# Joined decay products, separate PSUM banks for two score streams, a new instruction order, and half of a broadcast issued by ScalarE's queue

**Profiler page.** One profiled execution on the slowest core, in us unless ns is written; L12 is line 12 of the kernel. 1 busy time (PEld: TensorE's weight loads), 2 busy tenths in 40 slices (PEclk: granted clock), 3 DMA queues, 4 the chain that ended last, 5 costly groups with the idle time before them and its releaser, 6 DMA issues. The chain is left out here.

```text
span 238.2 us, 4546 instructions; the slowest of 8 cores (235.3 to 238.2 us)
## 1 busy us (share of the span) xinstructions
PE 190.1 (80%) x1276; PEld 165.1 (69%) x1276; DVE 146.0 (61%) x616; ACT 117.4 (49%) x317; POOL 128.3 (54%) x245
## 2 busy tenths in 40 slices
PE   1358888899839939755268579999999999999993
PEld 1258786799739809631166255999989899989993
DVE  5382346433386995789867886648999944425122
ACT  2277968653515403100002033369758975996551
POOL 6001678899995986899799689480222200000000
PEclk9999799999976995999758956999999999999999
DMA  5599201746421454360505340750500000000000
GB/s 146 154 365 303 78 1 46 202 115 176 104 70 45 128 141 131 90 176 24 154 1 140 98 117 1 202 155 0 159 20 12 0 3 11 4 0 1 14 0 11
DMA packets 21448, 21.44 MB, mean 90 GB/s; under 512 B 2726, under 2 KB 20784, under 8 KB 21168
## 3 DMA queue, kind: packets, MB, share of 16 engines
q1 hardware_dynamic: 20992, 20.77, 31.1%
q10 hardware_dynamic: 432, 0.39, 0.6%
HBM read 6.21 MB, written 0.26 MB: 27 GB/s over the span
## 5 line engine op out<-in xcount | busy, mean ns | idle before, releaser
L805 ACT ACTIVATE late<-bank,vec 128x128 f32<-128x128 f32 x144 | 40.6, 371 | 14.8 <-PE bank L503 14.7
L503 PE MATMUL bank<-late,w 128*128 128x128 f32 x288 | 39.0, 284 | 0.1
L503 PE MATMUL bank<-w,late 128*128 128x128 f32 x288 | 38.0, 279 | 1.0 <-ACT late L805 1.0
L503 PE MATMUL bank<-mul,ones_hd 128*128 128x128 f32 (+2 forms) x72 | 28.6, 489 | 12.8 <-POOL mul L871 8.6
L503 PEld LDWEIGHTS bank<-late,w 128*128 128x128 f32 x288 | 35.5, 196 | 3.0 <-issue 2.2
L503 PEld LDWEIGHTS bank<-w,late 128*128 128x128 f32 x288 | 34.4, 192 | 2.4 <-ACT late L805 1.8
L503 PE MATMUL bank<-m_terms,ident 128*128 128x128 f32 x144 | 23.7, 334 | 11.0 <-issue 9.6
L1137 DVE TENSOR_TENSOR terms<-bank,moves 128x64 f32<-128x64 f32 x128 | 28.2, 220 | 5.6 <-DMA moves<-send 2.9
L1144 DVE TENSOR_REDUCE bank<-terms 128x8 f32<-128x72 f32 x128 | 29.6, 231 | 2.6
L503 PEld LDWEIGHTS bank<-m_terms,ident 128*128 128x128 f32 x144 | 22.2, 244 | 12.7 <-issue 12.6
L503 PEld LDWEIGHTS bank<-mul,ones_hd 128*128 128x128 f32 x72 | 12.2, 208 | 19.9 <-POOL mul L871 12.4
(11 more groups left out here) (170 smaller groups left out, 333.6 us busy)
## 6 DMA issues: line engine op xcount, KB each, us to landing
ops<-send SPq DMA_DIRECT2D x64, 128.0 KB, 2.5
w<-in_w SPq DMA_DIRECT2D x2, 2304.0 KB, 12.2
moves<-send SPq DMA_DIRECT2D x32, 128.0 KB, 2.5
moves<-send SPq DMA_DIRECT2D x32, 64.0 KB, 2.1
x_tok<-in_x SPq DMA_DIRECT2D x2, 256.0 KB, 5.2
late<-in_w SPq DMA_DIRECT2D x2, 256.0 KB, 6.8
late<-in_wmod ACTq DMA_DIRECT2D x1, 256.0 KB, 6.8
out<-x_tok SPq DMA_DIRECT2D x4, 64.0 KB, 1.5
```

Source lines behind the costliest of these rows:

```text
L503: return pe.matmul(out, lhs_t, rhs, start=start, stop=stop)
L805: act.activation(hid[n_ % 2][:, m, :], ps_ffn[n_ % 3][:, m * N:(m + 1) * N], ACT.Silu, bias=vec[:, BE1 + part * HB + m:BE1 + part * HB + m ...
```

**Old kernel.**

- median of the timed runs: 239.16 us
- span of the profiled execution, slowest core (core 2): 238.2 us
- spans of the eight cores: 235.3 to 238.2 us
- PE (TensorE) busy: 190.1 us (80%)
- VectorE busy: 146.0 us (61%)
- GpSimd busy: 128.3 us (54%)
- ScalarE busy: 117.4 us (49%)
- mean granted TensorE clock, core 2: 0.921 of full speed
- DMA queue that carries weights, `ops` and `moves`: 20.77 MB

**Task.**

```python
# x: (4, 1024, 128) f32; 16 heads of 8; mod = six vectors from silu(c) @ wmod
h = layernorm(x) * (1 + ca) + sa
xx = previous_token(h) - h
proj = lambda mix, W: einsum('btd,ed->bte', h + xx * mix, W)
r = proj(x_r, W_r);  w = -softplus(proj(x_w, W_w));  k = tanh(proj(x_k, W_k))
v = proj(x_v, W_v);  g = sigmoid(proj(x_g, W_g))
a, b = l2norm(proj(x_a, W_a)), l2norm(proj(x_b, W_b))
def step(S, ins):                      # S: 8x8 per head, scanned over 1024 tokens
    Sa = einsum('bhvk,bhk->bhv', S, a_t)
    S = S * exp(w_t)[:, :, None, :] + Sa[..., None] * b_t[:, :, None, :] + v_t[..., None] * k_t[:, :, None, :]
    return S, einsum('bhvk,bhk->bhv', S, r_t)
x = x + ga * ((groupnorm(o) * gn_w + gn_b) * g @ W_o.T + b_o)
h = layernorm(x) * (1 + cb) + sb
# router: top 2 of 8 experts; each expert and one shared expert is 128 -> 512 -> 128 with silu
x = x + gb * moe(h)
```

**Patch.**

- The order of the tree's operands in `send` becomes q, k, b (from b, k, q), and the projections change places with them. At each tree level GpSimd decays the two operands of `terms_kq` with one instruction over both halves where it used two: half the instructions, each of twice the elements.
- The p stream of the tree sums into bank 6 and no longer into bank 2. The k and q stream uses bank 5 alone for tiles 4 to 7. Bank 2 belongs to the experts, and their third hidden step no longer waits for the last tree results.
- For tiles 0 to 4, the last four of the eight `moves` DMAs are issued by ScalarE's queue.
- All numbers of `PLAN` are new, and with them the order of steps on each engine.

```diff
-PROJ = ["b", "a", "w", "k", "v", "r", "g"]
-B0 = 0
-K0 = B0 + N
-Q0 = K0 + N
-P0 = Q0 + N
+PROJ = ["a", "b", "w", "k", "v", "r", "g"]
+Q0 = 0
+K0 = Q0 + N
+B0 = K0 + N
+P0 = B0 + N
+SPLIT_KQ, SPLIT_M = (), (0, 1, 2, 3, 4)
...
-    "dve_mod": [4.94, 7.31],
-    "dve_stat": [5.91, 6.11, 6.51, 6.71, 10.48, 10.68, 11.08, 11.28],
-    "pe_gates": [5.31],
-    "pe_mod": [4.36],
-    "pe_hidden": [122.55, 125.47, 130.66, ...
-    "pe_sq0": [17.48, 22.48, 28.64, 34.74, 46.98, 66.55, 73.69, 94.62],
-    "pe_sp2": [71.59, 93.35, 115.05, 124.59],
+    "dve_mod": [10.69, 10.82],
+    "dve_stat": [12.17, 12.41, 12.93, 13.17, 13.69, 14.38, 17.51, 17.75],
+    "pe_gates": [8.41],
+    "pe_mod": [9.9],
+    "pe_hidden": [130.7, 132.84, 133.95, ...
+    "pe_sq0": [25.89, 31.28, 37.3, 50.62, 62.21, 86.56, 103.14, 124.1],
+    "pe_sp2": [81.62, 100, 117.73, 141.39],
...
-        ps_p = bank[2]
+        ps_p = bank[6]
...
         def ps_kq(t):
-            return bank[5 + t % 2]
+            return bank[5 if is_own(t) else 5 + t % 2]
...
+        def right_left(t, l):
+
+            h = 2 ** l
+            both = send[t % SENDS][:, Q0 + h:Q0 + h + 2 * (K0 - Q0 - h)].rearrange("p (x y i) -> p x y i", x=2, i=h)
+            return both[:, :, ::2, :]
...
-                    for row in range(K):
+                    for row in range(K // 2 if t in SPLIT_M else K):
                         sp.dma_start(moves[t % 2][row:128:K, :, some], send[t % SENDS][:, P0 + some.start:P0 + some.stop])\
                             .then_inc(ev(f"m_sent{t % 2}"), 16)
...
-                            wait(pe, "rank_kq2", (t - 1) * RANKS[2])
+                            wait(pe, "rank_kq2", (t if t > PRE else t - 1) * RANKS[2])
...
-                    if n_ == 2:
-                        pe.wait_ge(ev("rank_p2"), OWN)
-                        pe.wait_ge(ev("gv2"), OWN)
...
+                if step == "act_send_m":
+                    act.wait_ge(ev("m_ready"), t + 1)
+                    wait(act, "p_new2", own(t) + 1)
+                    wait(act, "moved", (t - 1) * C)
+                    wait(act, "s_terms", (own(t) - 1) * O_PARTS)
+                    some = slice(0 if is_own(t) else N, 2 * N)
+                    for row in range(K // 2, K):
+                        act.dma_start(moves[t % 2][row:128:K, :, some], send[t % SENDS][:, P0 + some.start:P0 + some.stop])\
+                            .then_inc(ev(f"m_sent{t % 2}"), 16)
...
-                        _, (k_l, _), (_, q_r), _ = tree_left_right(t, l)
-                        lam_l, lam_r = decay(t, l)
-                        for x, (at, by) in enumerate(((k_l, lam_r), (q_r, lam_l))):
-                            to = terms_kq[l][:, x, :, 2 ** l].rearrange("p (g i) -> p g i", i=2 ** l)
-                            pool.tensor_tensor(to, at, bc(by, [128, N >> (l + 1), 2 ** l]), ALU.mult).then_inc(ev(f"dec_kq{l}"), 1)
+                        by = decays(t, l).rearrange("p (g x o) -> p x g o", x=2, o=1)
+                        to = terms_kq[l][:, :, :, 2 ** l].rearrange("p x (g i) -> p x g i", i=2 ** l)
+                        pool.tensor_tensor(to, right_left(t, l), bc(by, [128, 2, N >> (l + 1), 2 ** l]), ALU.mult).then_inc(ev(f"dec_kq{l}"), 1)
```

More of the change, by code:

```diff
@@ L215 @@
-    "pool_s": [106.62, 107.83, 124.19, 133.6, 144.9, 150.92, 157.74, 164.09],
-    "pool_u": [39.29, 46.71, 51.91, 75.94, 85.32, 104.28, 128.35, 134.81],
-    "sp_send": [29.31, 34.27, 41.76, 66.62, 73.14, 94.93, 116.18, 127.76],
-    "sp_send_m": [46.72, 51.68, 61.64, 78.58, 85.19, 106.92, 132.76, 144.69],
-    "sp_store": [155.03, 173.35, 192.76, 207.75],
+    "act_center": [120.35, 144.45, 168.19, 191.28],
+    "act_cond": [3.67],
+    "act_dec": [22.24, 27.18, 32.3, 38.8, 43.18, 56.31, 65.15, 78.97],
@@ new lines @@
+    "act_g": [45.12, 55.52, 65.41, 73.25],
+    "act_gate": [45.47, 56.04, 67.19, 74.94],
+    "act_gates": [10.09],
+    "act_gn": [121.94, 146.47, 170.2, 192.91],
+    "act_gnc": [120.17, 145.71, 168.36, 190.02],
+    "act_h1": [17.09, 22.95, 27.87, 32.9, 39.53, 46.07, 61.84, 70.35],
+    "act_h2": [129.73, 157.28, 180.14, 201.57],
+    "act_k": [21.13, 26.08, 31, 37.95, 43.82, 53.23, 63.04, 75.38],
+    "act_ln1": [14.42, 18.94],
+    "act_ln2": [128.48, 154.81, 177.67, 200.42],
+    "act_m": [48.69, 57.32, 69.85, 80.33, 86.7, 103.07, 140.1, 157.63],
@@ new lines @@
+    "act_mix": [10.67, 10.93, 11.2, 11.46, 11.73, 11.99, 12.26],
+    "act_norm": [24.6, 29.53, 33.25, 39.88, 51.73, 60.34, 67.83, 83.18],
+    "act_qb": [21.78, 26.43, 31.18, 36.36, 46.48, 55.21, 66.88, 78.16],
+    "act_r": [45.29, 55.87, 67.63, 85.75],
+    "act_rt_copy": [141.58, 166.22, 188.05, 209.54],
+    "act_rt_logit": [133.81, 160.46, 183.8, 205.78],
+    "act_rt_relu": [130.89, 158.48, 181.81, 202.49],
+    "act_rt_tanh1": [135.73, 161.45, 184.95, 206.92],
+    "act_rt_tanh2": [140.01, 165.02, 186.58, 208.51],
@@ new lines @@
+    "act_send_m": [49.02, 57.65, 70.71, 80.51, 98.55],
+    "act_silu": [132.75, 134.14, 135.79, 143.37, 144.63, 147.97, 150.35, 151.43, 154.9, 159.38, 162.38, 165.11, 167.11, 169.12, 171.7, 174.08,
+        175.16, 177.76, 182.72, 183.87, 185.02, 188.94, 190.2, 191.45, 194.4, 196.78, 197.86, 203.39, 205.84, 206.99, 210.43, 211.51, 212.6, 214.87,
+        215.95, 218.42],
+    "act_sq": [21.49, 26.72, 31.47, 38.12, 42.87, 54.9, 64.84, 78.66],
+    "act_u": [54.72, 60.17, 74.74, 85.95, 101.22, 122.11, 145.88, 161.52],
@@ new lines @@
+    "act_v": [22.07, 27.01, 31.78, 38.63, 44.94, 55.69, 67.46, 75.2],
+    "act_w": [21.31, 26.25, 31.95, 38.43, 41.38, 51.54, 64.64, 78.47],
+    "dve_add": [55.57, 56.11, 56.63, 57.15, 57.73, 58.31, 58.84, 59.59, 60.11, 60.82, 61.62, 62.61, 63.24, 63.76, 64.28, 64.8, 66.22, 67.39, 67.92,
[6 rows of a table added]
+    "dve_aggr": [12.65, 12.79, 13.41, 13.55, 14.01, 17.99, 18.13, 18.27],
+    "dve_aggr2": [126.77, 152.28, 176.48, 197.8],
+    "dve_b": [23.29, 31.23, 36.36, 44.79, 54.09, 62.39, 70.79, 86.81],
+    "dve_copy": [108.3, 113.29, 130.77, 139.14, 153.46, 159.4, 170.57, 177.4],
@@ new lines @@
+    "dve_edge": [33.4],
+    "dve_expert": [141.16, 142.91, 143.55, 147.95, 148.91, 152.63, 153.62, 155.84, 163.46, 165.52, 165.86, 168.22, 170.08, 171.91, 175.3, 176.82,
+        177.55, 180.57, 187.08, 187.42, 187.83, 188.23, 192.48, 193.27, 198.08, 198.51, 199.47, 209.01, 209.36, 209.76, 210.16, 213.48, 214.37,
+        217.03, 217.92, 219.69],
+    "dve_eye": [5.17],
+    "dve_fab": [22.91, 27.91, 33.47, 39.64, 49.1, 57.87, 68.06, 80.95],
+    "dve_fb": [22.71, 27.7, 32.86, 39.53, 45.5, 57.55, 67.79, 80.69],
@@ new lines @@
+    "dve_gate": [124.78, 149.81, 174.09, 196.04],
+    "dve_gates": [10.98, 11.38, 11.84, 17.09, 17.31],
+    "dve_ginv": [121.65, 146.66, 169.51, 192.31],
+    "dve_gn": [122.42, 149.38, 173.68, 194.93],
+    "dve_inv": [23.12, 28.12, 33.58, 39.85, 49.3, 58.13, 68.32, 81.21],
+    "dve_inv2": [128.21, 152.91, 177.1, 198.36],
+    "dve_keep": [14.3],
[5 rows of a table added]
+    "dve_lnrec": [14.15, 18.67],
+    "dve_lnvar": [13.93, 18.48],
+    "dve_mask": [98.12],
+    "dve_mix": [14.62, 14.82, 15.02, 15.23, 15.43, 15.63, 15.83],
@@ new lines @@
+    "dve_mod": [10.69, 10.82],
+    "dve_modp": [10.91, 11.31],
+    "dve_move": [54.66, 55.86, 56.38, 56.9, 57.42, 57.99, 58.58, 59.33, 59.86, 60.46, 61.27, 62.26, 62.98, 63.5, 64.02, 64.54, 65.71, 67.14, 67.66,
[6 rows of a table added]
+    "dve_o": [113.95, 118.25, 133.09, 141.39, 157.83, 161.84, 172.35, 179.4],
+    "dve_og": [163.84, 181.91, 201.04, 221.27],
+    "dve_out": [164.17, 182.23, 201.36, 221.6],
[9 rows of a table added]
+    "dve_rg": [60.59, 75.65, 103.54, 122.17],
+    "dve_rr": [60.26, 75.23, 102.86, 104.92],
+    "dve_rt_den": [138.55, 163.38, 185.21, 207.19],
@@ new lines @@
+    "dve_rt_first": [137.57, 161.64, 184.64, 206.61],
+    "dve_rt_gap": [135.53, 161.25, 184.25, 206.23],
+    "dve_rt_half": [138.2, 163.23, 185.06, 207.03],
+    "dve_rt_index": [136.83, 161.33, 184.33, 206.31],
+    "dve_rt_inv": [138.76, 163.68, 185.41, 207.39],
+    "dve_rt_ixf": [137.36, 161.57, 184.57, 206.54],
+    "dve_rt_lead": [138.47, 163.31, 185.13, 207.11],
+    "dve_rt_second": [137.95, 163.01, 184.84, 206.81],
+    "dve_rt_sinv": [139.52, 164.56, 186.08, 208.05],
+    "dve_rt_sum": [139.06, 164.05, 185.69, 207.66],
@@ new lines @@
+    "dve_rt_top": [134.26, 160.68, 184.02, 205.99],
+    "dve_rt_tot": [139.32, 164.37, 185.89, 207.86],
+    "dve_rt_u": [139.82, 164.83, 186.35, 208.32],
+    "dve_rt_w": [140.66, 164.9, 186.42, 208.39],
+    "dve_scores0": [70.23, 88.98, 107.22, 125.73],
+    "dve_scores1": [76.89, 77.04, 92.95, 93.11, 110.45, 110.74, 130.61, 131.06],
+    "dve_scores2": [84.76, 102.09, 121.82, 143.19],
+    "dve_start": [3.53],
+    "dve_stat": [12.17, 12.41, 12.93, 13.17, 13.69, 14.38, 17.51, 17.75],
+    "dve_stat2": [126.38, 151.9, 176.09, 197.5],
@@ new lines @@
+    "dve_var": [121.14, 146.46, 169.28, 192.11],
+    "dve_var2": [127.05, 152.56, 176.75, 198.01],
```

(134 more changed lines are left out.)

122 lines of the change are left out of this document (4 added, 118 removed), and 96 rows, old and new, of the table PLAN.

**Estimate beforehand.** GpSimd's tree bounds until the experts begin at about 140 us, then full PE; 239.2 - 3.4 - 1 + 2.4 + 1.2 = 238.4 us, with another 0.9 us off for PE 237.5 us, range 231 to 244 us.

**After the run.** New time over old: 1.014, so slower.

The changed kernel takes 243.18 us (median of four runs, 242.64 to 244.17) against 239.68 us for the kernel before beside it. The ratio is 1.014, with a 95% interval of 1.0086 to 1.0194. In the profiled execution the slowest core ends at 241.8 us and the fastest at 234.0 us; before, the cores lay between 235.3 and 238.2 us.

The account below looks back on a forecast made before the run.

Parts of the forecast that it names:

- the later start: First 17 us: layer-norm statistics behind modulation and gates' matmuls put the first projections 2.4 us later, entered as 2.4 us lost.
- one bank less: k and q stream without its second bank: leftover tile 7 tree work, plus gaps between tiles' experts, 1.2 us lost.
- a less idle PE: Middle stretch, before the experts: PE idles less, which may bring another 0.9 us of gain.
- strongest way to a slower kernel: Experts' first steps wait behind ScalarE's queue: one 2 us gap before each of four tiles' experts, 245 us; slower: chance 0.40.
- The joined decays: GpSimd's tree: one instruction for two saves 0.55 us a tile, 3.9 us before the experts, 3.4 us counted.
- The shared issue of the moves: Moves transfers: four fewer issues each save 2.6 us, counted as 1 us gain; ScalarE pays 2.6 us a tile, mostly beside the path.

**Why the prediction was wrong.**

**What was measured.** The change made the kernel 3.5 us slower (243.18 against 239.68 us, ratio 1.014). The main cause that a run shows is the new order of the first 17 us. With that order alone put back and everything else left changed, the kernel took 239.22 us, 4.0 us less, and its ratio to the kernel before was 0.9979 (0.9934 to 1.0025). The prediction said 237.5 us with 231 to 244 us around it: the time lies within the range, and the direction was wrong. The new order is where it failed. It entered 2.4 us for the later start and 1.2 us for one bank less and for gaps, and took 0.9 us off again for a less idle PE, for which it gave no row. The ratios put the whole new order at some 7 us, told under what stays open.

**The late start, mis-sized.** The prediction traced it rightly: the statistics on VectorE now stand behind the modulation and the gates, and it put the first projections 2.4 us later. They came 2.4 us later (17.8 against 15.4 us on the slowest cores). The term that failed is that a delay of 2.4 us at the start was entered as 2.4 us at the end; it cost 4.0 us. Two things went into that. On the means of the timed runs 2.0 us of it is seen on the middle core, and 1.9 us is that the slowest core ends further behind the middle one. And in the profiled executions, one of each kernel, the delay had grown on the way: with the start put back, the first `h` came 2.5 us sooner, the walk over the state 4.6 us and the experts 5.4 us. TensorE's pace bears on this: three of the eight cores of the changed kernel ran their matmuls slowly for longest, leaving that pace only between 29 and 32 us (0.64 us for a pair that took 0.39 us on another core), where with the old start two did, until 27 to 30 us. Between these cores alone the experts began 3.0 to 4.1 us sooner. That the pace made the growth was not isolated.

**The slowest core, not considered.** The metric is the slowest of eight cores, and the sum was made for a typical one. The middle core of the changed kernel ends at 237.1 us on the mean of the runs and ended at 236.5 us before. The slowest ends at 241.6 us and ended at 238.2 us. So 0.6 us of the loss is seen on a typical core, and the gap from there to the slowest grew from 1.7 to 4.5 us. With the old order of the first 17 us put back it was 2.6 us. In the profiled execution the slowest core had its experts' first input at 138.3 us, the latest of all, and then a low clock while PE had a full queue. The timeline of PE on that core, and then on core 0, which ended at 237.3 us:

```profile
217.44 0.41 PE L519 MATMUL bank<-late,wr 128*32 128x128 f32 x2 [0.55 <-ACT late L810]
217.77 4.57 PE L519 MATMUL bank<-late,w 128*128 128x128 f32 x24
```

```profile
214.30 0.41 PE L519 MATMUL bank<-late,wr 128*32 128x128 f32 x2 [0.55 <-ACT late L810]
214.63 2.94 PE L519 MATMUL bank<-late,w 128*128 128x128 f32 x24
```

The same 24 matmuls took 4.57 us on one core and 2.94 us on the other. Over the whole expert part PE was busy 95.7 us on the first and 93.0 us on the second. Three of the eight cores show a fallen clock in this stage, two near 215 to 218 us and one near 190 us; before the change no core has such a fall between 160 us and the last slice, where PE had hardly a gap. It isn't the whole of the gap: the other two ended at 238.6 and 237.8 us, and in another timed execution the slowest core (241.1 us) had a mean granted clock of 0.943, higher than on five of the other seven.

**The sooner begin of the experts, given back in their own stage.** The prediction counted 1.2 us for leftover tree work and gaps between the tiles' experts. The experts did begin sooner, at 136.9 against 139.4 us (median of the cores). But the time from the first tile's input to the last tile's grew from 72.1 to 77.2 us. From the first input to the end it is 3.5 us more: PE's idle time went from 5.4 to 8.0 us and its busy time from 92.1 to 93.0 us. The idle time lies in small waits at the borders of the tiles, the longest 0.7 us. So the prediction's strongest way to a slower kernel, a gap of 2 us ahead of each tile's experts, did not come (its own figures make 245.5 us of it, not 245). The less idle PE of the middle stretch, which the prediction credited with 0.9 us, did come: 114 matmuls ran between 100 and 140 us on the slowest core, where 96 had. But it is the same sooner begin, and it was lost with it. That TensorE was full in the expert part before was read rightly; that a new order would leave it so was not to be had from that row. Which steps make the waits stays open: putting the whole old order behind the walk into the changed kernel gave 248.09 us, with 11.2 us idle, since it held up the walk. The start put back left this stage as long as it was.

**The joined decays, mis-sized.** The prediction took 0.18 us a level and a 458 ns instruction from a neighbouring group; the joined ones take 449 ns for the two upper levels and 519 ns for the lowest. GpSimd's busy time fell by 3.7 us, near the 3.9 us forecast. Of this the prediction counted 3.4 us for the end. With the joined decays alone in the kernel before, the time was 238.55 us, 1.5 us less than before: the experts began 2.6 us sooner. The step that failed is that GpSimd's share of busy time, 90%, was taken as the share of a saving that comes through.

**The shared issue of the moves, mis-sized.** The prediction counted 1 us of gain, from the waits of the kernel before (VectorE waited 1.7 us for these transfers on core 0 there), and ScalarE's price as mostly beside the path. With all transfers issued by SyncE again, the changed kernel took 247.15 us, so the share gained 4.0 us in the new order (3.1 us by the ratios): VectorE's walk waited 9.3 us for transfers without it and 2.3 us with it, on core 0. The price is a matter of the order too. Put into the old order behind the joined decays, the same share gave 249.27 us where the joined decays alone gave 238.55 us. Four issues held ScalarE's queue for 2.5 to 4.0 us ahead of what the next tiles needed, and PE waited 5.7 to 7.8 us for ScalarE's `ab_wide`, for which it had waited 0.7 us at most with the joined decays alone. The Trainium skill, on the page "DMA: Bandwidth & Descriptors", section "Rules for kernel authors", says that spreading DMAs over issuing engines brings no bandwidth and only saves issue time. These runs agree as to the issue time: one `moves` issue takes 600 ns on SyncE's queue (median) and 626 ns on ScalarE's, so four take 2.4 us off SyncE's queue. No run here shows the bandwidth.

**The banks.** With the new banks added to the joined decays in nearly the old order, the kernel took 240.25 us, ratio 0.9986 against 0.9938 without them. That is a cost of some 1.2 us, with intervals that overlap a little; the prediction had the same 1.2 us as its term for both banks and gaps together, so that it left nothing for the gaps.

**What stays open.** The ratios to the kernel before make a chain: 0.9938 with the joined decays, 0.9986 with the new banks added, 1.0271 with the new order added as well, and 1.0140 with ScalarE's issue, which is the changed kernel. In microseconds that is -1.5, +1.2, +6.8 and -3.1. Of the 6.8 us of the new order the late start is 4.0 us, measured with ScalarE's issue in place. What holds the rest was not taken apart further than to the longer expert stage. Nor is it shown why the cores of the changed kernel end further apart.

**What to carry to other kernels.**

When an engine's queue is full from some point on, a small delay in the first microseconds is not a constant: follow it over several tiles, and put the steps that the first tile needs ahead of all that can wait. Before moving DMA issues to a compute engine, name the instruction that stands behind them in that queue; the same four issues gained 4.0 us in one order and lost over 10 us in another. Where the metric is the slowest of several cores, look at all cores before and after, since one core can lose much more than the middle one.

**What the runs showed of the hardware that was not expected.**

- One GpSimd `tensor_tensor` over 128x128 elements took 449 ns where one over 128x64 took 321 ns, with operands from the `lam` tile. Joining two of them saves 193 ns; the last 64 elements a partition cost only 128 ns.
- In one program on two cores (each with its own tokens), the same run of 24 matmuls took 2.94 us on one core and 4.57 us on another, after the same short waits of 0.64 and 0.55 us, with mean granted clocks of 1.00 and 0.83 in the 10 us around it:

```profile
211.00:221.00 10.00, 8.16 (x58) 6.93 (x59) 3.22 (x19) 7.06 (x19) 0.00 (x0) 1.00 0.02 7
```

```profile
214.00:224.00 10.00, 8.41 (x49) 7.38 (x49) 2.05 (x11) 6.17 (x17) 0.00 (x0) 0.83 0.02 7
```

- A row's granted clock of 1.00 did not always go with the faster pace. In the changed kernel, between 20 and 30 us and at 1.00 on both, one core ran 40 matmuls in 9.15 us and another 53 in 7.70 us; the same pair of projection matmuls took 0.64 us on the first and 0.39 us on the second.
